# A fused Mamba and mixture-of-experts block: zero products on TensorE, a re-cut router, and another order of VectorE's work in the expert stage

## What was changed

Zero products of 256 columns replace those of 512, there are more of them in the front, and 16 stand in the scan stage. Two bound products stand elsewhere in TensorE's program. The group score is the largest of six pair sums instead of top-two by minima and maxima. GpSimd makes the pair differences of the masked scores. VectorE's order in the tail differs, with the check spread over pairs 4 to 7.

```diff
-WARM_UP = [7, 2]
-                        mm(ps_warm[:], warm[:].broadcast_to([P, P]), warm[:].broadcast_to([P, TOK]))
+                def zeros(count, out=ps_warm):
+                    for _ in range(count):
+                        mm(out[:, 0:OWN], warm[:].broadcast_to([P, P]), warm[:].broadcast_to([P, OWN]))
...
                     pe.wait_ge(warm_ready, 1)
-                    zeros(0)
+                    zeros(15)
                     center_x(FAR)
...
                     mod_vectors(w_mod01, ps_mod01, 2)
+                    zeros(2)
                     variance(FAR)
                     center_x(NEAR)
+                    zeros(5)
                     variance(NEAR)
                     spread_taps()
-                    zeros(1)
+                    zeros(4)
                     project(FAR)
...
+                    s_wait("u_B")
+                    zeros(16, bank[7])
+                    bound_products(0)
                     setup_res()
-                    s_wait("u_B")
-                    bound_products(0)
...
                     mm(ps_y[:], ident[:], flat(y_one[:]), start=False).then_inc(scan_pe.sem, 1)
-                    bound_products(1)
...
                     mm(ps_xc2, center[:], x[:, OWN_COLS], stop=False)
+                    if t == 0:
+                        bound_products(1)
                     pe.wait_ge(yg_ready, t + 1)
...
+                def subtract_pairs(t):
+                    masked = by_expert(2)
+                    ej = masked.unsqueeze(2).broadcast_to([P, SUB, EXPERTS, EXPERTS])
+                    ei = masked.unsqueeze(3).broadcast_to([P, SUB, EXPERTS, EXPERTS])
+                    pool.wait_ge(router, t * ROUTER_STEPS + MASKED_STEPS)
+                    G.tensor_tensor(pair[:], ej, ei, ALU.subtract).then_inc(pairs_subtracted, 1)
...
-                    steps.step(V.tensor_tensor(hi2, four[:, :, :, 0], four[:, :, :, 1], ALU.max))
-                    steps.step(V.tensor_tensor(lo2, four[:, :, :, 0], four[:, :, :, 1], ALU.min))
...
-                        steps.step(V.tensor_tensor(top1, hi2[:, :, 0], hi2[:, :, 1], ALU.max))
-                        steps.step(V.tensor_tensor(mid1, hi2[:, :, 0], hi2[:, :, 1], ALU.min))
-                        steps.step(V.tensor_tensor(low1, lo2[:, :, 0], lo2[:, :, 1], ALU.max))
-                    else:
-                        steps.link(V.tensor_tensor(mid1, mid1, low1, ALU.max))
-                        steps.step(V.tensor_tensor(gs, top1, mid1, ALU.add))
+                def route_sums(steps):
+                    steps.step(V.tensor_tensor(two[:, :, 0:3], quads[:, :, 0:3], quads[:, :, 1:4], ALU.add))
+                    steps.step(V.tensor_tensor(two[:, :, 3:5], quads[:, :, 0:2], quads[:, :, 2:4], ALU.add))
+                    steps.link(V.tensor_tensor(two[:, :, 5], quads[:, :, 0], quads[:, :, 3], ALU.add))
+                    steps.step(V.tensor_reduce(gs, two, AX.X, ALU.max))
...
                     expert(t, 1)
+                    expert(t, 2)
                     if t == 0:
                         scale_down(DOWN_UNITS[0])
-                    route_ranks(steps, 0)
-                    route_ranks(steps, 1)
-                    expert(t, 2)
-                    if t == 0:
-                        scale_down(DOWN_UNITS[1])
-                    route_ranks(steps, 2)
+                    route_ranks(t, steps)
                     route_selected(steps)
                     route_weights(t, steps)
                     expert(t, 3)
                     if t == 0:
+                        scale_down(DOWN_UNITS[1])
+                    expert(t, 4)
+                    if t == 0:
                         scale_down(DOWN_UNITS[2])
                         scale_down(DOWN_UNITS[3])
-                    for q in range(4, PAIRS):
-                        expert(t, q)
-                        if t == 0 and q == 4:
-                            check_sums(check)
-                            for group in range(2, 5):
-                                bound_state(check, group)
-                        if t == 0 and q == 5:
-                            check_decays(check)
+                        check_sums(check)
+                    expert(t, 5)
+                    if t == 0:
+                        for group in range(2, 5):
+                            bound_state(check, group)
+                    expert(t, 6)
+                    expert(t, 7)
+                    if t == 0:
+                        check_decays(check)
+                    expert(t, 8)
```

More of the change, by code:

```diff
@@ L74 @@
 MID_ACT = ["sq", "lnv", "rstd", "explog"]
-MID_DVE = ["xn", "h", "h_hi", "h_lo", "combine"]
-ROUTER_STEPS = 24
+MID_DVE = ["xn", "h", "h_hi", "h_lo"]
+ROUTER_STEPS, MASKED_STEPS = 20, 14
 LAST_STEPS = 2 * SUB * LAST
@@ L202, in build_program, with by_expert @@
         gb_row = sb("gb_row", [P, P])
+        def by_expert(k):
+            return rt[:, k].rearrange("p (s e) -> p s e", e=EXPERTS)
+        comb = by_expert(COMB)
         SG_RING, ACT_RING, WEIGHED_RING = 3, AHEAD + 2, 3
@@ L253, in build_program @@
         mid_dve = Steps(sem("mid_dve"), MID_DVE)
-        router = sem("router")
+        router, comb_ready, pairs_subtracted = sem("router"), sem("comb_ready"), sem("pairs_subtracted")
         g_ps, u_ps, down_ps, shared_added = sem("g_ps"), sem("u_ps"), sem("down_ps"), sem("shared_added")
@@ L444, in s_wait @@
                     pe.wait_ge(scan_dve.sem, scan_dve.done(0, step))
-                def zeros(k):
-                    for _ in range(WARM_UP[k]):
-                        mm(ps_warm[:], warm[:].broadcast_to([P, P]), warm[:].broadcast_to([P, TOK]))
+                def zeros(count, out=ps_warm):
+                    for _ in range(count):
+                        mm(out[:, 0:OWN], warm[:].broadcast_to([P, P]), warm[:].broadcast_to([P, OWN]))
                 def own_front():
                     pe.wait_ge(warm_ready, 1)
-                    zeros(0)
+                    zeros(15)
                     center_x(FAR)
@@ L768, in weigh @@
                     if q == 0:
-                        act.wait_ge(mid_dve.sem, mid_dve.done(t, "combine"))
+                        act.wait_ge(comb_ready, t + 1)
                     if q > WEIGHED_RING:
@@ L882, in run @@
                     if r == CHUNKS:
+                        subtract_pairs(1)
                         for q in range(1, ROUTED - LAST):
@@ L887, in _ @@
                 low_gate_weights(0, 6)
+                subtract_pairs(0)
                 for q in range(1, ROUTED - LAST):
@@ L1160, in link @@
                         self.settle()
-                def by_expert(k):
-                    return rt[:, k].rearrange("p (s e) -> p s e", e=EXPERTS)
-                den, biased, masked, rank, comb = (by_expert(k) for k in (0, 1, 2, 3, COMB))
+                den, biased, masked, rank = by_expert(0), by_expert(1), by_expert(2), by_expert(3)
+                gless = rt[:, 5, SG:2 * SG]
+                total, inverse = rt[:, 6, 0:SUB], rt[:, 6, SUB:2 * SUB]
                 grank = rt[:, 5, 0:SG]
[L1168 to L1171, removed]
+                quads = rt[:, 1].rearrange("p (q e) -> p q e", e=EPG)
+                two = rt[:, 6:8].rearrange("p a b -> p (a b)")[:, 0:SG * 6].rearrange("p (q k) -> p q k", k=6)
+                gs = rt[:, 0, 0:SG]
+                ranked = rt[:, 5, 2 * SG:3 * SG]
                 def route_scores(t):
@@ L1181, in route_scores @@
                     steps.link(V.tensor_tensor(biased, score[:], r_bias.unsqueeze(1).broadcast_to([P, SUB, EXPERTS]), ALU.add))
-                    steps.step(V.tensor_tensor(hi2, four[:, :, :, 0], four[:, :, :, 1], ALU.max))
-                    steps.step(V.tensor_tensor(lo2, four[:, :, :, 0], four[:, :, :, 1], ALU.min))
-                    return steps
-                def route_sums(steps, piece):
-                    steps.settle()
-                    if piece == 0:
-                        steps.step(V.tensor_tensor(top1, hi2[:, :, 0], hi2[:, :, 1], ALU.max))
-                        steps.step(V.tensor_tensor(mid1, hi2[:, :, 0], hi2[:, :, 1], ALU.min))
-                        steps.step(V.tensor_tensor(low1, lo2[:, :, 0], lo2[:, :, 1], ALU.max))
-                    else:
-                        steps.link(V.tensor_tensor(mid1, mid1, low1, ALU.max))
-                        steps.step(V.tensor_tensor(gs, top1, mid1, ALU.add))
+                    return steps
+                def route_sums(steps):
[3 more added lines that the diff above has]
+                    steps.step(V.tensor_reduce(gs, two, AX.X, ALU.max))
                 def route_groups(steps, piece):
@@ L1200, in route_groups @@
                     if piece == 1:
-                        steps.link(V.tensor_reduce(grank.rearrange("p (s g) -> p s g", g=NG), gpair[:], AX.X, ALU.add))
-                        steps.step(V.tensor_scalar(grank, grank, float(TOPG), None, ALU.is_lt))
```

(17 more changed lines are left out.)

## The computation

```python
h = layernorm(x) * (1 + ca) + sa            # ca, sa, ga, cb, sb, gb from silu(c) @ wmod
x = x + ga * mamba(h)                       # 2048 tokens, width 128, inner 256, state 16
h = layernorm(x) * (1 + cb) + sb
x = x + gb * ffn(h)

def ffn(h):                                 # 16 experts in 4 groups, 128 wide, 2 shared
    scores = sigmoid(h @ router_w.T)
    s = scores + bias
    group_score = top_k(s.reshape(-1, 4, 4), 2)[0].sum(-1)
    gmask = the 2 best groups
    masked = where(gmask, s, -1.0)
    topk_idx = top_k(masked, 4)[1]
    tw = 2.5 * scores[topk_idx] / (sum + 1e-20)
    routed = sum over experts of tw * (silu(h @ gate) * (h @ up)) @ down
    return routed + shared_expert(h)
```

## The kernel as it stood

| what | us |
|---|---|
| median time | 82.79 |
| profiled execution, its own time | 82.52 |
| span of that execution, slowest core (core 5) | 80.9 |
| spans of the 8 cores | 76.1, 75.8, 80.2, 80.9, 80.6, 80.9, 80.6, 77.3 |
| TensorE busy | 63.6 |
| VectorE busy | 51.4 |
| TensorE waiting for expert products of VectorE, 44 to 76 us | 4.5, in 5 waits (longest 1.6) |
| GpSimd, one addition of 128x512 | 1.29 |
| VectorE, the check on decays, 66.14 to 69.5 us | 3.4 |
| last instruction of an engine (the flag); the stores follow | 76.3 |

### One profiled run, no edit

How to read it: one execution, slowest core, us unless ns; L and a number is a source line. 1 busy time by engine, 2 the same in 40 slices (tenths; PEclk the granted TensorE clock), 3 DMA queues, 4 the chain that set the end, 5 groups by cost and what they waited for, 6 DMA issues and landing times.

```text
span 80.9 us, 1304 instructions; the slowest of 8 cores (75.8 to 80.9 us)
## 1 busy us (share of the span) xinstructions
PE 63.6 (79%) x327; PEld 48.5 (60%) x327; DVE 51.4 (64%) x139; ACT 37.5 (46%) x82; POOL 13.8 (17%) x20
## 2 busy tenths in 40 slices
PE   3999699999999602999996999688967979299200
PEld 1257225888976302842494999578858969199000
DVE  0020445783447689999694088779979889759700
ACT  0612468005498899599601419511229962600000
POOL 3000000000000000497930000000000749430000
PEclk9999999999999996555589999999999999999995
DMA  0978999998100000000000000000000000000030
GB/s 0 182 132 219 328 294 324 346 333 342 50 4 0 4 0 0 0 0 0 8 0 0 0 0 0 0 0 12 0 0 0 0 0 0 0 8 0 0 85 0
DMA packets 2012, 5.40 MB, mean 67 GB/s; under 512 B 337, under 2 KB 1361, under 8 KB 1618
## 3 DMA queue, kind: packets, MB, share of 16 engines
q1 hardware_dynamic: 1712, 5.15, 21.2%
q10 hardware_dynamic: 290, 0.13, 0.6%
HBM read 5.16 MB, written 0.13 MB: 65 GB/s over the span
## 4 chain that ended last, share of the span: by engine, by line
PE 41%; DVE 18%; issue 15%; ACT 14%; DMA 4%; DVEq 1%; SPq 0%; ACTq 0%
PE bank L336 41%; DMA center<-center_in 4%; DVE work L1258 2%; DVE w_down L972 2%; DVE bound L987 2%; ACT th L687 2%; DVE pair_sum L1278 2%; ACT th L693 2%; ACT v_one L698 2%; ACT L633 1%; ACT work L777 1%; ACT normed L700 1%; DVE decayed L993 1%; DVE pair L1226 1%; DVE rt L1230 1%
## 5 line engine op out<-in xcount | busy, mean ns | idle before, releaser
L863 POOL TENSOR_TENSOR w_gate_lo<-w_gate,w_gate_hi 128x384 fp32r<-128x384 f32 x6 | 7.2, 1224 | 32.5 <-ACT w_gate_hi L642 32.5
L336 PE MATMUL bank<-w_down,work 128*128 128x128 f32 x72 | 9.0, 274 | 0.0
L336 PEld LDWEIGHTS bank<-w_down,work 128*128 128x128 f32 x72 | 8.5, 192 | 0.0
L796 ACT ACTIVATE work<-bank 128x512 f32<-128x512 f32 x9 | 5.5, 609 | 5.4 <-PE bank L336 5.2
L872 POOL TENSOR_TENSOR routed<-routed,work 128x512 f32<-128x512 f32 x3 | 3.9, 1287 | 23.0 <-ACT work L777 23.0
L336 PE MATMUL bank<-h_hi,w_up_hi 128*128 128x256 f32 x18 | 4.1, 307 | 4.5 <-DVE work L1258 4.5
L1258 DVE TENSOR_TENSOR work<-work,bank 128x512 f32<-128x512 f32 x9 | 6.1, 685 | 1.1 <-PE bank L336 0.7
L336 PEld LDWEIGHTS bank<-h_hi,w_up_hi 128*128 128x128 f32 x18 | 2.7, 189 | 5.6 <-issue 5.6
L777 ACT ACTIVATE work<-bank,rt 128x128 f32<-128x128 f32 x16 | 4.6, 375 | 2.3 <-PE bank L336 2.2
L336 PE MATMUL bank<-scaled,lates 128*128 128x256 f32 x4 | 2.0, 667 | 4.2 <-ACT scaled L750 4.2
L336 PE MATMUL bank<-warm 128*128 128x512 bf16 x9 | 4.2, 624 | 1.3 <-DVE warm L895 1.3
(11 more groups left out here) (196 smaller groups left out, 149.0 us busy)
## 6 DMA issues: line engine op xcount, KB each, us to landing
w_gate<-w_gate_in SPq DMA_DIRECT2D x1, 1152.0 KB, 10.9
w_up<-w_up_in SPq DMA_DIRECT2D x1, 1152.0 KB, 13.8
w_down<-w_down_in SPq DMA_DIRECT2D x1, 1152.0 KB, 15.7
lates<-lates_in SPq DMA_DIRECT2D x1, 528.0 KB, 8.2
setup<-setup_in SPq DMA_DIRECT2D x1, 263.0 KB, 5.4
x_sb<-x SPq DMA_DIRECT2D x2, 128.0 KB, 3.4
projs<-projs_in SPq DMA_DIRECT2D x1, 208.5 KB, 6.2
w_mod<-w_mod_in ACTq DMA_DIRECT2D x1, 128.0 KB, 3.7
```

The source lines that it names most:

```text
L336: return nc.tensor.matmul(out, lhsT, rhs, start=start, stop=stop)
L796: nc.scalar.activation(sg[:, q % SG_RING], ps_g[q % GU][:], ACT.Silu).then_inc(sg_ready, 1)
L863: G.tensor_sub(w_lo[0][:, units], w_gate[:, units], w_hi[0][:, units]).then_inc(lo_ready, 1)
```

## Expected

It took TensorE's half clock after 4.21 us idle to bound the scan stage, and a full VectorE the expert stage. 82.8 - 2.2 (scan) - 2.6 (expert) + 0.3 (front) gave about 78.3, stated as 78.5 us, range 76.9 to 80.4.

## Timing with the edit

Faster: a run takes 5.3% less time than it did.

The changed kernel takes 0.947 of the time of the kernel before (95% interval 0.938 to 0.956), about 78.4 us against 82.8. Its four executions took 78.11, 78.84, 80.50 and 80.54 us, median 79.67; the ratio goes by the first two, since executions in which one die of the chip ran behind, or that lie more than 1.5% above the fastest, are set aside, and of all ten executions of this kernel in the study, whose median is 80.5 us, only those two are kept. The profiled execution took 78.11 us.

What follows compares the result with a forecast made beforehand.

Steps and rivals of the forecast that it cites:

- The total: Whole kernel: 82.8 us less the scan and expert gains plus the front's cost, 78.5 us, range 76.9 to 80.4.
- The front: Front, on TensorE: the added zero products lie ahead of two variance products on the path, plus 0.3 us.
- already had 1.00: Front: TensorE was taken to run at its full clock there before the change.
- The scan stage: Zero products close most of TensorE's 4.21 us gap, the clock stays at 1.00, normalisation starts earlier: minus 2.2 us.
- the forecast let the normalisation start 2 us after yg: End of scan stage: yg starts at 39.65 instead of 40.65, the normalisation near 41.7 instead of 43.9 us.
- The strongest way to a slower kernel: Clock falls later, half rate reaches the expert products: some 4 us lost against 3 gained, 83.8 us; slower: chance 0.04.
- The expert stage: Expert stage: less work and idle time on VectorE, which then bounds it; it ends about 2.6 us earlier.
- Its split: Expert stage: pair subtraction 0.6 us, group scores about 0.5, and waits mostly removed by moving expert products 6 and 7.
- the pair subtraction: Expert stage, router: VectorE loses this step, 0.6 us net of overlap.
- GpSimd's differences: Expert stage: GpSimd's 1.3 us for that size hide behind two expert products and a scaling.
- TensorE's waits for expert products: Expert stage before: five waits of TensorE for VectorE, 4.5 us in all.

## Looking back

### Why the prediction was right, and which steps of it were not

The cause of the measured gain is two things that add up. First, more zero products in the front bring TensorE to its full rate on every core by 9 to 11 us, instead of only on some. The taps product, which starts then, took 1.12 to 1.15 us on all 40 cores of the five traced executions with the new zero products, and on 8 of 24 with the old ones (2.07 on the rest). The front of the slowest core ends at 25.4 us or earlier instead of 27.6, and alone this took the kernel from 83.1 to 79.3 us. Second, the expert stage takes 29.97 us instead of 32.40 on every core, and alone this took it from 83.1 to 80.5 us. Together, without any change to the scan stage, they took it from 82.8 to 77.6 us: 5.3 us, where the two alone sum to 6.4; the ratios agree within their intervals (0.955 x 0.964 = 0.921, against 0.930, 0.920 to 0.940). The third part, the zero products in the scan stage, is a loss: on the same chip as those 77.6 us the whole change took 80.9, and the two executions that its ratio goes by (78.1 and 78.8 us) are slower than all seven that the ratios of the two kernels without the 16 products go by (76.6 to 77.6). Moving the two bound products is worth nothing that can be seen: without the 16 zero products the ratio is 0.927 with the bound products moved and 0.930 with them in their old places.

- **The total.** Forecast 78.5 us, 76.9 to 80.4; measured 79.67 us median, about 78.4 by the ratio. It came out from one right term and two wrong ones that offset each other, which is luck. Over all ten executions of the changed kernel the median is 80.5 us, just above the range.
- **The front, forecast at plus 0.3 us, since TensorE "already had 1.00" there: wrong; it was the largest gain.** The latest front ended 2.2 us earlier (25.4 us for 27.6), that of the core that ended last 4.2 us (23.4), and alone the new zero products were worth 3.8 us. The step that failed is taking the granted clock for the rate. On core 5 before, the record says 1.00 for 30 us while the centring product takes 1.19 us and the taps product 2.07; core 0 of the same execution shows 0.67 and 1.12. Cores 2 to 6 ran most of the front at half rate until 16 to 17 us (core 2 had the full rate from 6.9 us and lost it at 9.5, which its granted clock does show, as 0.69 over 9 to 20 us), and those are the cores that end last, at 80 to 81 us instead of 76 or 77. The new zero products ahead of the variance products fill pauses of 0.7 to 1.1 us, and the taps product then takes 1.12 us on all eight cores; which of the two new groups does it was not tested apart. The Trainium skill, "TensorE: Matmul & The Clock Gate", section "Seeing it yourself", warns that clock events in a trace have been observed to be unreliable and wants them cross-checked; by this trace, 1.00 beside durations of nearly twice the length, that is so. The spans of the eight cores before, 76 to 81 us for the same work, were a hint that the prediction had in hand and did not follow.
- **The scan stage, forecast at minus 2.2 us: wrong in size and in sign.** In size, as VectorE sets the time from the front's last product to the y_one product, 10.91 to 10.94 us on every core of every kernel here. In the kernel before, the clock touches only the y_one product (2.05 or 1.10 us) and the time from the start of VectorE's yg to the end of the last w_res product (3.23 or 2.95 us), 1.25 us in all; the forecast let the normalisation start 2 us after yg, and it is 2.95 even at full rate, as the w_res products come after two VectorE products (yg and yg_near). In sign, as the 16 zero products do not keep the clock up. TensorE does the first products at full rate, is done early, and stands idle for up to 2.7 us until VectorE has y_direct; the clock first falls at 28 to 34.5 us instead of 25 to 31. On 13 of 16 core-executions the stage takes 15.1 to 16.5 us, as it does without them; on 3 the w_res products get the half rate too, and the stage takes 18.4 to 18.9 us. In the profiled execution of the changed kernel that core is the slowest one.
- **The strongest way to a slower kernel, the clock falling later and staying half into the expert products, 83.8 us: the late fall is there, the expert products are not reached.** On one core of the 16 traced (two executions of eight cores) TensorE had half rate from 33.5 to 47 us; the w_res products and the second normalisation ran slow, the stretch from the last w_res product to the flag became 1.7 us longer, and the expert products began at 48.6 us at full rate. That execution took 80.5 us and not 83.8, as the front's gain, which the forecast did not have, stands against it. The same page of the Trainium skill, section "Part 1: The HAM clock gate", has the observation free-running, not started by the kernel; this trace fits that, as the first falls on eight cores with one program lie 6.6 us apart, from 27.9 to 34.5 us, while their fronts end within 2 us of each other. With the slowest of eight cores as the time, an unlucky point on one is enough.
- **The expert stage, forecast at minus 2.6 us: right, 2.43 measured.** Its split was off by little. The new order of VectorE's work, with the old router, gave 1.03 us where 1.5 was left for it; less work on VectorE gave 1.40 where 1.1 was counted, because a step of the router costs its time up to the next start (0.79 us for the pair subtraction, not 0.6). GpSimd's differences hid as forecast, 1.05 us for the 1.3 assumed. TensorE's waits for expert products went from 4.5 us to 2.2 with the order alone and to 1.2 with the shorter router; 3.3 us fewer waits gave 2.4 us, as the stage is then VectorE's.

### What to carry to other kernels

Read TensorE's rate from the durations of products of one shape, in several cores, and only then from the granted clock; where cores with the same program differ by 5 us, find the line at which they part before costing any change. Zero products paid here where real products follow soon and TensorE itself is on the path (the front: 3.8 us alone). Where TensorE waits for another engine anyway, as in this scan stage, running it faster made the wait longer (up to 2.7 us) and moved the fall of the clock to later products, which cost 3 us or more on 3 of 16 cores: ask which products should have the full rate, and what TensorE does just ahead of them. A step moved off a full VectorE is worth its distance to the next start, not its busy time.

### What was not expected of the hardware

- The granted clock was recorded as 1.00 from the start on all cores of all kernels, also where products took 1.19 us instead of 0.67; after its first recorded change it agrees with the durations in the stretches shown here.
- Half rate can leave a stage no slower: with every product of the scan stage at twice its time (2.05 us instead of 1.10) the y_one product starts at the same 10.92 us after the front.
- The point at which the clock first falls in the scan stage differs between the cores of one execution by 5 to 7 us (25 to 31 us before, 27.9 to 34.5 after), and on three cores this decided 3 us or more of the core's time.
- GpSimd took 1.05 us for differences of two broadcast views of 32 numbers into 512 elements, where sums of two full 512-element tiles took 1.29 us.
